# Reordering the engine programs of a two-layer graph network kernel: where the fill-in work stands, two vector norms in parts, and the projection bias inside a weight

**Profile.** The page is one execution under the profiler, slowest core; times in us unless marked ns, Lnnn a source line. Parts: engine busy times, 40 slices in busy tenths (PEclk is TensorE's granted clock), DMA queues, the critical chain, the costliest instruction groups (busy, mean ns, idle before and its releaser), DMA issues.

```text
span 640.6 us, 8669 instructions
## 1 busy us (share of the span) xinstructions
PE 570.3 (89%) x2939; PEld 460.1 (72%) x2939; DVE 478.9 (75%) x1044; ACT 328.4 (51%) x619; POOL 259.0 (40%) x290
## 2 busy tenths in 40 slices
PE   3988899989999798999999939998979997998976
PEld 2767787667778586888776627777867886686866
DVE  7689998979996777578968766666765555677764
ACT  7867886767656612122147534445346774323161
POOL 4747776756787215346716920004010221022020
PEclk9999999999999898999999969998999997999979
DMA  9300000000010201113040200000020000110004
GB/s 316 123 2 1 1 1 2 2 1 1 2 67 2 65 0 34 34 36 74 13 140 3 65 0 1 1 0 2 0 83 0 1 1 1 36 49 0 1 4 158
DMA packets 15045, 21.11 MB, mean 33 GB/s; under 512 B 3260, under 2 KB 6000, under 8 KB 15002
## 3 DMA queue, kind: packets, MB, share of 16 engines
q1 hardware_dynamic: 13674, 17.94, 8.9%
q10 hardware_dynamic: 1328, 2.62, 1.2%
HBM read 18.00 MB, written 2.56 MB: 32 GB/s over the span
## 4 chain that ended last, share of the span: by engine, by line
PE 58%; DVE 21%; ACT 6%; issue 6%; POOL 4%; DMA 3%; DVEq 1%; SPq 1%; ACTq 0%; POOLq 0%
PE p L2050 6%; PE p L1887 4%; PE p L2168 4%; PE pQ L2168 4%; PE pQ L1903 3%; PE pH L1903 3%; DVE onehot L1294 3%; PE p L2285 2%; PE p L2135 2%; PE pKV L2135 2%; PE pQ L2347 2%; PE pH L2062 2%; PE p L1903 1%; PE pKV L1932 1%; DMA nodes<-in_x 1%
## 5 line engine op out<-in xcount | busy, mean ns | idle before, releaser
L973 POOL TENSOR_TENSOR Loh<-onehot,whl 128x512 fp32r<-128x512 f32 x85 | 89.4, 1052 | 47.7 <-DVE onehot L1294 47.7
L1294 DVE TENSOR_SCALAR onehot<-iota_src,srclo 128x128 fp32r<-128x128 f32 x170 | 74.8, 480 | 0.7 <-DVE flagint L1306 0.7
L2050 PE MATMUL p<-G,ATs 128*128 128x512 f32 x300 | 73.5, 402 | 0.0
L1887 PEld LDWEIGHTS p<-Roh,Loh 128*128 128x128 f32 x340 | 47.6, 190 | 31.6 <-issue 27.7
L2050 PEld LDWEIGHTS p<-G,ATs 128*128 128x128 f32 x300 | 57.7, 194 | 12.7 <-issue 0.7
L1887 PE MATMUL p<-Roh,Loh 128*128 128x200 f32 x340 | 53.2, 279 | 11.8 <-POOL Loh L973 4.6
L564 ACT ACTIVATE away<-iota_key,key 128x200 f32<-128x200 f32 x85 | 38.8, 456 | 24.3 <-PE p L1887 24.2
L1903 PE MATMUL pQ<-wsl,xT 128*128 128x512 f32 x168 | 47.4, 411 | 2.4 <-DVE xT L1208 2.4
L1903 PE MATMUL pH<-wsl,xT 128*128 128x512 f32 x168 | 45.4, 397 | 0.0
L1145 POOL TENSOR_TENSOR xT<-xn,xT 128x512 fp32r<-128x512 f32 x10 | 12.9, 1288 | 74.7 <-ACT xT L795 74.3
L991 POOL TENSOR_TENSOR ATs<-AT,ATs 128x1280 fp32r<-128x1280 f32 x10 | 29.5, 2950 | 29.7 <-ACT ATs L624 29.4
(11 more groups left out here) (629 smaller groups left out, 1448.8 us busy)
## 6 DMA issues: line engine op xcount, KB each, us to landing
xb<-in_x SPq DMA_DIRECT2D x9, 256.0 KB, 2.7
out<-nodes SPq DMA_DIRECT2D x9, 256.0 KB
wraw<-in_L_mix_w_qkv ACTq DMA_DIRECT2D x2, 1024.0 KB, 7.8
raw<-in_L_mix_w_qkv SPq DMA_DIRECT2D x2, 1024.0 KB, 5.1
nodes<-in_x SPq DMA_DIRECT2D x1, 1024.0 KB, 9.1
wraw<-in_L_mix_w_qkv SPq DMA_DIRECT2D x1, 1024.0 KB, 11.4
wraw<-in_L_gnn_W SPq DMA_DIRECT2D x1, 1024.0 KB, 13.6
raw<-in_L_mix_w_out SPq DMA_DIRECT2D x1, 1024.0 KB, 5.2
```

The lines of the kernel that those rows point to most:

```text
L973: pool.tensor_tensor(Loh[:, g % SLOTS], o, w, ALU.mult).then_inc(S["oh_pool"], 1)
L1294: ins = v.tensor_scalar(onehot_[:, g % SLOTS, c, :], iota_src[:], srclo[:, 2 * g + c:2 * g + c + 1], None, ALU.is_equal)
L1887: ins = pe.matmul(pW[g % 2][:, 0:T * WIN], Loh[:, g % SLOTS, c, part, :], Roh[:, g % RSLOTS, c, :], start=(c + part == 0), stop=(c + part ...
L2050: ins = pe.matmul(pG[u][:, :], ATs[:, u, x, s_, :], G[:, y, s_, :], start=(s_ + n == 0), stop=(s_ == T - 1 and n == 2))
```

**Old kernel.**

- median of 3 runs: 639.48 us (638.75 to 640.98)
- profiled execution: 642.34 us, its span 640.6 us
- TensorE matmul busy: 570.3 us, 89% of the span
- VectorE busy: 478.9 us, 75%
- ScalarE busy: 328.4 us, 51%
- GpSimd busy: 259.0 us, 40%
- mean granted TensorE clock: 0.968

**Task.**

```python
xn = _layernorm(x, axis=-1)
x = x + _L0_gnn_ref(xn, edge_index, edge_weight, W, b) + _L0_mix_ref(xn, w_qkv, w_out, b_out)
x = x + _L0_ffn_ref(_layernorm(x), W, b)        # 7 small layers on a few columns
xn = _layernorm(x, axis=-1)
x = x + _L1_gnn_ref(xn, U, s, Vt, bias, src, dst, edge_weight) + _L1_mix_ref(xn, w_qkv, w_proj, b_proj)
x = x + _L1_ffn_ref(_layernorm(x), ...)         # Haar split, fc1, gelu, fc2 on the low band
...
# _L1_mix_ref
q = jax.nn.softmax(q, axis=-1)
k = jax.nn.softmax(jax.nn.elu(k) + 1.0, axis=-2)
context = jnp.einsum('bhnd,bhne->bhde', k, v)
out = jnp.einsum('bhnd,bhde->bhne', q, context)
return out @ w_proj + b_proj
```

**Patch.** It keeps the computation, but for the place where one bias is added, and changes these orders.

- First layer: the degrees are summed before the last query product and in three pieces with the folded output weights between them; the key sums stay in PSUM at first; the first transpose of the queries comes after eight steps of the aggregation, where it came after three; the second comes after ten, where it came after nine; VectorE finishes aggregated tile 0 before it scales the third query tile.
- Small layers: `layer(20)` to `layer(23)` stand before the first transpose of the second layer's norm. That norm's coefficients are made in two parts, with a `rest_of` between, and small intermediates go to PSUM.
- Second layer's products: the last two query products are taken out of the loop. One comes after the last key product, one after the spread of the keys' maximum.
- Keys' product: the column sums and the four scalings come before the last fill-in transposes; the steps 24 to 29 of the low-rank sum are spread otherwise.
- The projection bias is added, an eighth for each of the eight heads' softmax rows, into the folded weight `MW` (4 matmuls of one row pair), where it was added in each of the ten mixings.
- Last stage: the final norm of a group is split into a variance part and a rest, one loop step apart; gelu of group 0 is in the loop; low, inner and outer products alternate.

```diff
             relu(19)
+            relu(20)
+            relu(21)
             ln_sqrt(5, *GROUPS[0])
-            relu(20)
+            relu(22)
 
...
             norm1(0, 0, True)
-            relu(21)
             xt1_hi(0, 0)
+            relu(23)
             norm1(1, 1, True)
-            relu(22)
-            relu(23)
-            for t in range(T):
-                u = t % 2
+            relu(24)
...
+            for t in range(T - 2):
+                for k in BESIDE_Q[t]:
+                    relu(k)
+                xt1_hi(t + 1, (t + 1) % 2)
+                first_exp(t)
+                for k in BESIDE_TURN[t]:
+                    relu(k)
+                first_elu(t)
                 for k in BESIDE_K[t]:
                     relu(k)
-                act.wait_ge(S["nu_mm"], t + 1 + after["nu_mm"])
-                act.activation(ulow[:, u, :], pV[:, RANK:2 * RANK], ACT.Copy).then_inc(S["nu_hi"], 1)
+                first_ulow(t)
                 if t == 1:
                     answer_rows(3)
                     answer_rows(4)
+                norm1(t + 2, t % 2)
                 if t == 3:
                     ln_sqrt(6, *GROUPS[1])
-                if t + 2 < T:
-                    norm1(t + 2, u)
+            xt1_hi(T - 1, (T - 1) % 2)
+            first_elu(T - 2)
+            first_ulow(T - 2)
+            first_elu(T - 1)
...
+            first_ulow(T - 1)
             a2_hi(0)
             a2_hi(1)
             act.wait_ge(S["cmb_ps"], 1 + after["cmb_ps"])
             act.activation(kmaxb[:], pH[:, :], ACT.Copy).then_inc(S["cmb_ok"], 1)
             zexp(0, 0, True)
+            first_exp(T - 2)
+            a2_hi(2)
             zexp(1, 1, True)
-            a2_hi(2)
             a2_hi(3)
+            first_exp(T - 1)
             for t in range(T):
                 u = t % 2
+                if t == T - 1:
+                    act.wait_ge(S["zr_ok"], 1 + after["zr_ok"])
+                    act.wait_ge(S["z_mm"], T + after["z_mm"])
+                    for b, bank in enumerate((pK, pV)):
+                        act.activation(xn[:, b, :], bank[:, :], ACT.Copy, scale=ksum[:, b:b + 1]).then_inc(S["zs_a"], 1)
...
             for t in range(T):
+                if t == 7:
+                    ln_sqrt(8, *FOURS[1])
                 if t + 2 < T:
                     r2_hi(t + 2, t % 2)
                 if t == 1:
@@ -912,19 +936,22 @@
                     act.wait_ge(S["w1_mm"], 1)
                     act.activation(W1[:, 0], pKV[0][:, :].rearrange("p (c n) -> p c n", c=2), ACT.Copy).then_inc(S["w1_hi"], 1)
                     ln_sqrt(7, *FOURS[0])
+                if t == 4:
                     sums_hi(0)
-                if t == 5:
+                if t == 6:
                     low_hi(0)
-                if t == 7:
-                    ln_sqrt(8, *FOURS[1])
+                if t == 8:
                     sums_hi(1)
+                    gelu(0)
+                    doubled(0)
             low_hi(1)
             ln_sqrt(9, *FOURS[2])
-            gelu(0)
+            gelu(1)
             sums_hi(2)
-            gelu(1)
+            doubled(1)
             low_hi(2)
...
@@ -1194,12 +1222,17 @@
                 step(ins)
 
             def ln_coefficients(n, t0=0, t1=T):
-
+                ln_variance(t0, t1)
+                ln_roots(n, t0, t1, small[:, 2, t0:t1])
+
+            def ln_variance(t0, t1):
+                v.tensor_scalar(small[:, 3, t0:t1], mv[:, t0:t1, 1], EPS, None, ALU.add).then_inc(S["ln_var"], 1)
+
+            def ln_roots(n, t0, t1, y):
                 var, r = small[:, 3, t0:t1], rstd[:, t0:t1]
-                v.tensor_scalar(var, mv[:, t0:t1, 1], EPS, None, ALU.add).then_inc(S["ln_var"], 1)
                 v.wait_ge(S["ln_sqrt"], n)
                 step(v.reciprocal(r, r))
-                newton(var, r, small[:, 2, t0:t1])
+                newton(var, r, y)
                 v.scalar_tensor_tensor(nmr[:, t0:t1], mv[:, t0:t1, 0], -1.0, r, ALU.mult, ALU.mult).then_inc(S["ln_ok"], 1)
                 v.wait_ge(S["ln_ok"], n)
...
+                step(v.tensor_tensor(et[:], qv, pA[:, :] if t < T - 1 else xn[:, 0, :], ALU.mult))
                 step(v.tensor_reduce(dn, heads(et[:]), AX, ALU.add))
                 step(v.tensor_scalar(dn, dn, 1e-6, None, ALU.add))
                 step(v.reciprocal(dn, dn))
...
-            for t in range(T):
-                if t == T // 2:
-                    q_elu(T - 1, et, pT)
-                    v.wait_ge(S["q_elu"], T)
-                    v.wait_ge(S["ksb_ok"], 1)
-                    q_scaled(0)
+            m_lo(3)
+
+            def g_lo(t):
                 v.wait_ge(S["g_hi"], t + 1)
                 v.scalar_tensor_tensor(G[:, 1, t, :], nodes[:, t, :], dinv[:, t:t + 1], G[:, 0, t, :].bitcast(F32),
                                        ALU.mult, ALU.subtract).then_inc(S["g_lo"], 1)
+
+            for t in range(5):
+                g_lo(t)
+            q_elu(T - 1, et, pT)
+            v.wait_ge(S["q_elu"], T)
+            m_lo(2)
+            for t in range(5, 8):
+                g_lo(t)
+            v.wait_ge(S["ksb_ps"], 1)
+            q_scaled(0)
+            g_lo(8)
+            g_lo(9)
...
@@ -1537,9 +1586,9 @@
                 else:
                     v.tensor_tensor(w6[:, 1:2], bank[:, 2:3], w6[:, 0:1].bitcast(F32), ALU.subtract).then_inc(S["fw_lo"], 1)
 
+            step(aggregated(0))
             qt_lo(1)
             q_scaled(2)
-            step(aggregated(0))
...
@@ -1627,25 +1685,25 @@
             rest_of(18)
             answers(0)
             rest_of(19)
+            answered(0)
+            rest_of(20)
             new_coefficients(0)
-            rest_of(20)
+            rest_of(21)
+            new_roots(0)
+            rest_of(22)
             xt1_lo(0, 0)
-            rest_of(21)
-            rest_of(22)
             rest_of(23)
+            rest_of(24)
             v.wait_ge(S["kmax_z"], 1)
...
+            for t in range(T - 2):
+                first_sub(t)
+                for k in BESIDE_Q[t]:
+                    rest_of(k)
+                xt1_lo(t + 1, (t + 1) % 2)
+                for k in BESIDE_TURN[t]:
+                    rest_of(k)
                 if t == 2:
                     answers(1)
+                    answered(1)
                 if t == 3:
                     new_coefficients(1)
+                if t == 4:
+                    new_roots(1)
+                first_elu(t)
+                first_sum(t)
+                for k in BESIDE_K[t]:
+                    rest_of(k)
+                first_u(t)
+            xt1_lo(T - 1, (T - 1) % 2)
+            first_elu(T - 2)
+            first_u(T - 2)
+            first_elu(T - 1)
 
 
...
 
             a2_lo(0)
-            a2_lo(1)
             v.wait_ge(S["cmb_ok"], 1 + after["cmb_ok"])
             z_sub(0)
+            a2_lo(1)
+            first_sub(T - 1)
+            z_lo(0, 0)
             z_sub(1)
...
             for t in range(T):
                 u = t % 2
+                if t == 1:
+                    first_sum(T - 2)
+                    first_sum(T - 1)
+                if t == 2:
+                    v.wait_ge(S["sq"], 2 * T)
+                    step(v.reciprocal(sumq[:], sumq[:]))
+                if t == T - 1:
+                    column_sums()
                 if t + 2 < T:
                     z_sub(t + 2)
                 for k in steps_at(t):
@@ -1721,23 +1823,10 @@
...
@@ -1751,14 +1840,17 @@
                 v.tensor_tensor(xT[:, u, 1], pT[:, :].rearrange("p (c n) -> p c n", c=KC), xT[:, u, 0].bitcast(F32),
                                 ALU.subtract).then_inc(S["r2_lo"], 1)
 
+            v.wait_ge(S["ld_b2"], 32 + after["ld_b2"])
+            v.wait_ge(S["c1"], 8)
+            step(v.tensor_scalar(xn[0:2, 1, :], xn[0:2, 1, :], 1.0 / HEADS, None, ALU.mult))
+            step(v.tensor_copy(b2[0:2, :, :], xn[0:2, :, :]))
+            v.scalar_tensor_tensor(b2[0:2, :, :], b2[0:2, :, :].bitcast(F32), lomask[0:2, 0:1], xn[0:2, :, :], ALU.mult, ALU.add).then_inc(S["b2_ok"], 1)
+            for k in range(26, SUMS):
+                a2_lo(k)
             softmax(0, 0, True)
...
@@ -1774,11 +1866,15 @@
                 v.wait_ge(S["x3_ok"], t + 1 + after["x3_ok"])
                 v.bn_stats(row(stat, t), row(nodes, t)).then_inc(S["sx"], 1)
 
-            def final_norm(g):
+            def final_variance(g):
                 t0, t1 = FOURS[g]
                 v.wait_ge(S["sx"], 2 * t1)
                 aggregate_stats(t0, t1)
-                ln_coefficients(7 + g, t0, t1)
+                ln_variance(t0, t1)
+
+            def final_norm(g):
+                t0, t1 = FOURS[g]
+                ln_roots(7 + g, t0, t1, small[:, 2, t0:t1])
                 v.tensor_scalar(small[:, 1, t0:t1], rstd[:, t0:t1], 1.0, None, ALU.add)
...
+                if t == 5:
                     sums_lo(0)
-                if t == 5:
+                if t == 6:
                     low_lo(0)
                 if t == 7:
```

(167 more changed lines are left out.)

176 lines of the change are left out of this document (86 added, 90 removed).

**Forecast.** TensorE was taken to bound the kernel, its matmuls busy for 89% of the span. The sum was 639.5 - 19 (waits) - 4 (clock) - 1.4 (bias) + 2 (jobs ahead of others) = 617 us, range 606 to 631 us.

**Effect.** Change in run time: -4.6%.

The changed kernel took 610.97 us (610.00 to 611.55, 4 runs) against 640.21 us (638.75 to 640.98, 4 runs) for the kernel before: a ratio of 0.9544, 95% interval 0.952 to 0.9569. The change made it 29.2 us faster.

What follows compares the result with a forecast made beforehand.

Steps and rivals of the forecast that it cites:

- Six seams, 27.5 us of waits, of which 70% are won, 19 us.: At six seams between stages where the change acts, TensorE's waits make 27.5 us; 70% of them, 19 us, are won.
- Of the 8.9 us before the second layer's norm some 6 are won, since the layers put there need VectorE too.: Before the second layer's norm transpose, four small layers fill some 6 us of TensorE's 8.9 us; VectorE also makes norm coefficients.
- The wait for the first scaled queries vanishes.: First layer: TensorE's 3.7 us wait should vanish, since the queries' transposes come five steps of aggregation later.
- The waits behind the keys' maximum, the final norm and its low band are mostly filled.: Query products and output products put at these seams should mostly fill TensorE's waits there; no separate gain given.
- The wait behind the column sums is shortened but not removed.: TensorE's wait behind the column sums gets shorter but stays; no separate gain given.
- Each such pause is followed by a lower clock, and 4 us of it are regained.: Matmuls after each seam's pause run at a lower granted clock; 4 us regained over all seams together.
- The bias taken out of the ten mixings and put into four foldings removes 1.4 us.: Moving the bias from ten mixings to four foldings removes six matmuls of 0.23 us, 1.4 us.
- 2 us for jobs that stand ahead of others, such as table loads.: On ScalarE and VectorE, jobs now ahead of others, such as table loads for a gelu between square roots, cost 2 us.

**Why the prediction was right, where it was, and what it missed.**

The prediction was 617 us (606 to 631) and faster; measured were 610.97 us against 640.21 us. Its mechanism held: TensorE bounds the kernel, and the gain is idle time of TensorE at the seams between stages. TensorE's time without a matmul fell from 70.3 to 43.0 us. That is the main cause of the measured outcome, with 27.3 of the 30.8 us by which the span shrank. The forecast was 22.5 us faster and the measured gain 29.2 us: the waits were under-sized, and some other steps missed. Point by point:

- "Six seams, 27.5 us of waits, of which 70% are won, 19 us." Under-sized. These six waits fell to 3.9 us, so 23.6 us were won there, less 1.8 us by which another wait, before the low product, grew. With 2 us set against the 19 for jobs that stand in front of others, the forecast was 17 us of idle time less; it was 27.3. The rest came from smaller waits that I had left out of the sum: 2.5 us before the second scaled queries (1.4 after), 1.1 us for GpSimd's weights of the small layers (none), 1.6 us before a query product (0.5), 0.9 us before the transposes of the keys' maximum (none) and 1.8 us before the output products (none).
- "Of the 8.9 us before the second layer's norm some 6 are won, since the layers put there need VectorE too." This step missed part of its mechanism. The wait went altogether, and the stretch gained 9.8 us. With the small layers alone put back in their old order, a wait of 6.1 us returned and the work up to the keys' product took 6.7 us longer, so the estimate of 6 was good for the order. The other 2.8 us of the wait came from something that I took for a detail: intermediates moved from SBUF to PSUM. A clamp of twelve elements had taken 2.98 us beside GpSimd's subtractions and takes 0.18 us now. With only its own operand moved, in the kernel before, the wait was still 7.4 us and the time 640.35 against 639.63 us, since the next instruction with two SBUF inputs then took 1.97 us where it had taken 0.49.
- "The wait for the first scaled queries vanishes." Right: no row is left, and putting back this order alone cost 3.3 us (614.31 against 610.97), with a wait of 3.0 us.
- "The waits behind the keys' maximum, the final norm and its low band are mostly filled." Right for the maximum: 3.1 us went to nothing, and with the last query products back in the loop the stretch up to the keys' product was 3.7 us longer, though that kernel's time, 610.92 us, was no different. Half right for the norm (2.9 us to 1.7). Wrong for the low band: its own wait went from 3.7 to 1.2, but the low product of the second group now waits 2.5 us where it waited 0.7. The program order gives a reason, that this group's norm was moved one tile later; no run put it back. The end of the kernel, from the last mixing on, gained only 0.9 us.
- "The wait behind the column sums is shortened but not removed." Right: 3.0 us to 0.8. It did not pay there, by the next point.
- "Each such pause is followed by a lower clock, and 4 us of it are regained." The size came out near, by luck; the reason failed. I count as lost clock TensorE's busy time times what the granted clock lacks of 1.00, by windows of half a us: 15.7 us before, 11.3 us after, 4.4 us regained. (Busy time alone fell by 3.5 us, and 1.4 of those are the matmuls of the next point, so by that count it is 2.1.) Not each pause had cost clock: behind the wait of 2.93 us for softmaxed queries it had stayed at 1.00. And a shortened pause did not always give clock back. Between 220 and 485 us, behind the waits of the first layer, of the second layer's norm and of the keys' maximum, all of 10.2 us came back. Behind the column sums the loss grew from 3.0 to 5.1 us: a pause of 2.98 us had been followed by 48 matmuls in 6.1 us, and two pauses of 0.75 and 0.49 us were followed by the same 48 in 9.8 us. In the last stage it grew from 2.6 to 4.5 us, most of it behind the new wait of 2.5 us, where the clock was 0.54 for 11 us. And 1.7 us were lost near 80 us, which the change does not touch. In the variants whose clock stayed up behind the column sums, the work from the keys' last tile to the first mixing took 26.0 us where the changed kernel took 30.0.
- "The bias taken out of the ten mixings and put into four foldings removes 1.4 us." The trace bears it out: four matmuls of about 0.23 us stand at the folding, where the stretch is 0.6 us longer, and ten are gone from the mixings. No run took this part by itself.
- "2 us for jobs that stand ahead of others, such as table loads." The trace shows two more such loads, 15 against 13, and three of 1.28 us in the last 32 us where there was one. One of them stands before the first gelu on the chain that ended last. No run measured this term by itself.

What stays open: why the same two short pauses behind the column sums were followed by a lower clock in three traces (the changed kernel and two variants) and not in two (two other variants). Of the 9.9 us that the first layer gained, a run accounts for 3.2. The rest is read from the traces: the second wait fell from 2.5 to 1.4 us as the product with the key sums went from 3.27 to 0.68 us, the two stretches at half clock behind these waits (behind 221 and 250 us, 0.50) went, and so did the wait of 1.1 us for GpSimd. The orders behind the column sums and in the last stage were put back by no run either.

**What to carry to other kernels.**

Look for small VectorE instructions that take many times their usual time, and lay them beside GpSimd's timeline: if the end times agree, move every operand of that chain to PSUM, since moving one only hands the wait to the next. Judge an order by the stretch in which it acts and not by the total alone: taking out reorderings worth 6.7 and 3.7 us where they act changed the total by 3.0 us and by nothing that could be told from noise, since in their traces the clock stayed up at another place, where it had fallen in the changed kernel. And a pause that shrinks from 3 us to under 1 need not bring its clock back; measure the matmuls behind it.

**What the runs showed of the hardware that was not expected.**

- A fall of the clock that comes late and lasts: in the changed kernel, by windows of 1 us, it fell at about 513.2 us, 2.3 us after the last of the short pauses, and rose at about 523.4 us, while TensorE was busy almost all the time. In the kernel before it fell at about 537.8 us, still in the pause of 2.98 us, and rose 6.0 us after the pause.
- Behind the same pauses of 0.75 and 0.49 us it fell in three of five traces, and not behind a wait of 2.93 us in the kernel before. The Trainium skill ("TensorE: Matmul & The Clock Gate", Part 1) says that the clock has two levels, half and full, and that the engine's recent activity sets which; both levels are seen here, 0.50 and 1.00, and the five traces show that the same recent pauses are not enough to tell which it will be.
- Executions of one kernel differ: those of the changed kernel with eight matmuls more ahead of the keys' product had mean granted clocks from 0.983 to 0.992 and took 610.38 to 607.76 us.
- A stretch that no kernel changed, near 80 us, ran 3 to 4 us at half clock in the traces of the changed kernel and of four of its five variants, and not in those of the kernel before and of its variant; in the changed kernel the adjacency ended 1.8 us later than before.
- A VectorE instruction of twelve elements per partition took 2.98 us on SBUF and 0.18 us in PSUM, both beside GpSimd's subtractions.
